# Half of the first layer's input transposed on VectorE instead of TensorE, with the fourth projection ahead of the last two queries

## The chip, the cores and the metric

The kernel runs on one core of a Trainium2 chip. The metric is the device time of one execution in microseconds (us). The engines that matter are TensorE (PE, with its weight loads as PEld), VectorE (DVE), ScalarE (ACT), GpSimd (POOL), and SyncE (SP), which here only issues DMAs. Each engine runs its own list of instructions in order, and they wait for each other through semaphores.

## The reference

Two graph-attention layers and a layer norm, for N = 2048 rows of D = 256, with a 0/1 matrix `adj` of 2048x2048:

```python
def _gat_layer(x, W, adj):
    proj = x @ W                         # W: 256 x 512
    Wh, Ws = jnp.split(proj, 2, axis=-1)
    scores = Wh @ Ws.T
    a = jax.nn.softmax(scores, axis=-1) * adj
    out = a @ Wh
    out = out + x
    return jax.nn.leaky_relu(out, NEG_SLOPE)
...
x = _layernorm(x + _L0_gnn_ref(x, adj, L0_gnn_W_stack), axis=-1)
```

All is float32.

## The kernel before

The rows lie in T = 16 tiles of 128. The kernel rewrites the scores as x M x^T, where M is the product of the two halves of W: `x @ M` gives the *queries*, and x transposed gives the *keys*. Everything that TensorE multiplies is split into a rounded high part and a rest (`_hi`, `_lo`), and three products stand for one.

Ahead of the first score phase of the first layer (l = 0 in the code) stands a preparation, written out by hand on every engine:

- `transpose_w`, `first_m_high`, `first_m_low`: M from W.
- `transpose_x(l, u)`, for u = 0 to 7: four PE transposes of 128x128 (two row tiles times two halves of D, K = 2) into the PSUM tile `tp`, from `x_all`. ScalarE rounds the result to `keys_hi` (`keys_round`, L393), VectorE takes the difference to `keys_lo` (`keys_rest`, L581) and frees the half of `tp` two steps on (`keys_split`).
- `project(l, v)`, for v = 0 to 7: Wh from keys and W, in the PSUM tile `pv`, 12 matmuls of 256 columns (L902 to L904). ScalarE and VectorE split it to `wh` (`wh_round` L398, `wh_rest` L588). v = 2 and 3 need the keys up to u = 3.
- `queries(l, n)`, for n = 0 to 3: 12 matmuls of 512 columns (L920 to L922), six for each half f of D, one in each of two banks of the PSUM tile `scores`. ScalarE copies f = 0 (`store_y`, L404), VectorE f = 1 (L596), to `yT`. n needs keys 2n and 2n + 1, and from n = 2 on the banks of n - 2.
- `score(l, s, b)`, for row tile s: 24 matmuls (L942 to L944) over all four banks of `scores`. The first one needs all keys, all of `yT`'s copies, and the low part of the tile's queries: ScalarE's `round_y` (L418), then GpSimd's `split_y` (L284).

VectorE then takes maxima (L601), ScalarE exponentials (L456), VectorE multiplies by `adj` (L623), and DMAs move 32-row quadrants of the result to `moved`, from which VectorE transposes 32x32 blocks (L640), so that `weigh` can multiply by `wh`. The steady loops of both layers take most of the time.

x is loaded by SP in three parts, `X_PARTS`: rows 0 to 511, 512 to 1023, and 1024 to 2047 (`load_x(2)`). All loads of the start stand in SP's queue in this order: W of layer l = 0 (two), x in three parts, half of W of l = 1, `adj` of tile 0, the second half of that W by quadrants of 32 columns (L235, packets of 128 B), `adj` of tile 1. GpSimd's part at the start is `split_wa` (high and low part of W's first half), and then one `split_y` for each row tile.

## Time and profile before

| | us |
|---|---|
| median of 3 runs | 425.54 |
| lowest, highest | 424.98, 426.27 |
| the profiled execution | 425.95 |
| its span in the profile | 423.9 |
| PE busy | 416.0 |
| DVE, POOL, ACT busy | 332.9, 236.1, 213.5 |

The span is what the profiler's records cover; the execution's own time is 2.05 us more. PE is busy in nearly all of the span. The other engines have idle time, so their sums say nothing by themselves; what counts is whether PE waits for them somewhere.

### The profile page before, as it was taken

What the parts mean: (1) busy time and instruction counts of PE and PEld (TensorE: products, weight loads), DVE (VectorE), ACT (ScalarE), POOL (GpSimd) and SP (SyncE); (2) the same over time, 40 slices, a digit from 0 to 9 for tenths busy, and PEclk for the clock granted to TensorE, in tenths of its full rate; (3) what the DMA queues carried; (4) which work ended last, traced back from release to release, by engine and by line L of the source; (5) the groups of instructions that cost most, each with busy time, mean ns of one, the idle gap of its engine ahead of it and who ended that gap; (6) DMA issues with size and microseconds to landing.
All of it is one profiled execution on the core that took longest, in us unless ns stands there. A gap on an engine that the chain in (4) does not pass through costs nothing.

```text
span 423.9 us, 8232 instructions
## 1 busy us (share of the span) xinstructions
PE 416.0 (98%) x2217; PEld 360.0 (85%) x2217; DVE 332.9 (79%) x629; ACT 213.5 (50%) x507; POOL 236.1 (56%) x273
## 2 busy tenths in 40 slices
PE   8999999999999999999999999999999999999994
PEld 7988888888888888888989888888888888888894
DVE  3645989887888888888655589998898989899865
ACT  3533646555454545456443355564646555555560
POOL 2110257756565656665550016786868777777672
PEclk9999999999999999999999999999999999999998
DMA  7902767676666666665420067776766666666401
GB/s 249 244 28 55 207 202 209 200 199 192 198 191 198 188 197 188 192 194 171 113 87 0 24 199 225 202 209 197 218 207 205 196 209 189 211 182 215 141 12 37
DMA packets 37814, 71.86 MB, mean 170 GB/s; under 512 B 12960, under 2 KB 17824, under 8 KB 33696
## 3 DMA queue, kind: packets, MB, share of 16 engines
q1 hardware_dynamic: 31840, 63.47, 50.1%
q10 hardware_dynamic: 5952, 8.13, 7.4%
q8 instruction: 10, 0.16, 0.2%
q14 instruction: 12, 0.10, 0.1%
HBM read 36.96 MB, written 2.10 MB: 92 GB/s over the span
## 4 chain that ended last, share of the span: by engine, by line
PE 89%; DVE 4%; issue 2%; POOL 2%; ACT 1%; ACTq 1%; POOLq 0%; DVEq 0%
PE pv L976 26%; PE pv L988 13%; PE scores L942 13%; PE scores L943 13%; PE scores L944 13%; PE scores L922 2%; PE scores L920 2%; PE scores L921 2%; PE tp L884 2%; DVE bank_max L601 1%; POOL probsT_lo L292 1%; DVE probs L623 1%; PE pv L902 1%; PE tp L992 1%; ACT scores L456 1%
## 5 line engine op out<-in xcount | busy, mean ns | idle before, releaser
L292 POOL TENSOR_TENSOR probsT_lo<-probsT,probsT_hi 128x512 fp32r<-128x512 f32 x124 | 160.6, 1321 | 7.2 <-PE pv L988 4.1
L456 ACT ACTIVATE scores<-scores,neg_max 128x512 f32<-128x512 f32 x128 | 84.4, 659 | 98.5 <-DVE neg_max L606 98.5
L976 PE MATMUL pv<-wh,probsT_hi 128*128 128x512 f32 x496 | 117.8, 390 | 0.0
L976 PEld LDWEIGHTS pv<-wh,probsT_hi 128*128 128x128 f32 x496 | 92.9, 188 | 19.2
L623 DVE TENSOR_TENSOR probs<-scores,adj_sb 128x512 f32<-128x512 f32 x128 | 82.5, 685 | 25.7 <-ACT scores L456 25.7
L284 POOL TENSOR_TENSOR yT_lo<-yT,yT_hi 128x256 fp32r<-128x256 f32 x32 | 24.1, 753 | 140.2 <-ACT yT_hi L418 140.2
L942 PE MATMUL scores<-keys_hi,yT_hi 128*128 128x512 f32 x256 | 100.2, 391 | 0.6 <-DVE probs L623 0.6
L943 PE MATMUL scores<-keys_lo,yT_hi 128*128 128x512 f32 x256 | 100.0, 390 | 0.0
L944 PE MATMUL scores<-keys_hi,yT_lo 128*128 128x512 f32 x256 | 99.6, 389 | 0.0
L601 DVE TENSOR_REDUCE bank_max<-scores 128x1 f32<-128x512 f32 x128 | 86.6, 686 | 15.7 <-PE scores L944 14.3
L640 DVE STREAM_TRANSPOSE probsT<-moved 128x512 f32<-128x512 f32 x124 | 77.0, 678 | 0.1
L437 ACT CAST probsT_hi<-probsT 128x512 fp32r<-128x512 f32 x124 | 68.0, 618 | 2.5 <-DVE probsT L640 2.5
L988 PEld LDWEIGHTS pv<-wh,probsT_lo 128*128 128x128 f32 x512 | 65.6, 191 | 2.4
L988 PE MATMUL pv<-wh,probsT_lo 128*128 128x256 f32 x512 | 66.4, 283 | 0.0
L944 PEld LDWEIGHTS scores<-keys_hi,yT_lo 128*128 128x128 f32 x256 | 48.1, 188 | 10.3
L942 PEld LDWEIGHTS scores<-keys_hi,yT_hi 128*128 128x128 f32 x256 | 48.2, 188 | 10.0 <-issue 0.9
L943 PEld LDWEIGHTS scores<-keys_lo,yT_hi 128*128 128x128 f32 x256 | 48.2, 188 | 8.8
L418 ACT CAST yT_hi<-yT 128x256 fp32r (+1 forms) x32 | 13.0, 407 | 48.1 <-issue 29.1
L297 POOL TENSOR_TENSOR pv_lo<-pv_lo,x_all 128x256 f32<-128x256 f32 x31 | 23.0, 741 | 13.9 <-ACT pv_lo L426 13.8
L456 ACT ACTIVATION_READ_ACCUMULATOR scores<-scores,neg_max 128x1 f32 x128 | 26.1, 204 | 0.0
L426 ACT ACTIVATE pv_lo<-pv,inv_sum 128x256 f32<-128x256 f32 x31 | 14.6, 471 | 12.1 <-PE pv L988 9.8
L588 DVE TENSOR_TENSOR wh<-pv,wh 128x512 fp32r<-128x512 f32 x16 | 11.0, 687 | 12.2 <-ACT wh L398 12.2
(83 smaller groups left out, 364.6 us busy)
## 6 DMA issues: line engine op xcount, KB each, us to landing
adj_sb<-in_adj_dram SPq DMA_DIRECT2D x32, 1024.0 KB, 5.3
moved<-probs SPq DMA_DIRECT2D x372, 64.0 KB, 2.0
moved<-probs ACTq DMA_DIRECT2D x124, 64.0 KB, 2.8
out_dram<-normed SPq DMA_DIRECT2D x16, 128.0 KB, 4.9
x_all<-in_x_dram SPq DMA_DIRECT2D x2, 512.0 KB, 5.6
x_all<-in_x_dram SPq DMA_DIRECT2D x1, 1024.0 KB, 9.0
moved<-in_L_gnn_W_stack_dram SPq DMA_DIRECT2D x3, 256.0 KB, 3.5
moved<-in_L_gnn_W_stack_dram SPq DMA_DIRECT2D x4, 128.0 KB, 9.2
```

Of the source, the lines that this page charges most:

```text
L284: nc.gpsimd.tensor_tensor(yT_lo[:, b, :, :], yT[:, s, :, :], yT_hi[:, b, :, :].bitcast(F32), ALU.subtract).then_inc(yT_split, 1)
L292: nc.gpsimd.tensor_tensor(probsT_lo[:, j, :], probsT[:, j, :], probsT_hi[:, j, :].bitcast(F32), ALU.subtract).then_inc(probsT_split, 1)
L437: nc.scalar.copy(probsT_hi[:, j, :], probsT[:, j, :]).then_inc(probsT_hi_ready, 1)
L456: nc.scalar.activation(scores[:, c, :], scores[:, c, :], ACT.Exp, bias=neg_max[:, b:b + 1], accum_out=bank_sum[:, b, c:c + 1]).then_inc(ex ...
L601: nc.vector.tensor_reduce(bank_max[:, b, c:c + 1], scores[:, c, :], AX_X, ALU.max).then_inc(bank_max_ready, 1)
L623: nc.vector.tensor_tensor(kept, exps, allowed, ALU.mult).then_inc(masked, 1)
L640: nc.vector.transpose(probsT[:, j, :].rearrange("p (i a q) -> p a i q", i=JB, a=A), moved[:, b, :, (j // 2) * D:(j // 2 + 1) * D].rearrang ...
L942: nc.tensor.matmul(dst, yT_hi[:, b, k, :], hi, start=(k == 0), stop=False)
L943: nc.tensor.matmul(dst, yT_hi[:, b, k, :], lo, start=False, stop=False)
L944: mm = nc.tensor.matmul(dst, yT_lo[:, b, k, :], hi, start=False, stop=(k == K - 1))
L976: mm = nc.tensor.matmul(pv[:, b, :], hi, wh[:, m, :], start=m == 0, stop=False)
L988: mm = nc.tensor.matmul(pv[:, b, 0:D], lo, wh[:, m, 0:D], start=False, stop=m == T - 1)
```

## The change

- Rows 1024 to 2047 of x are loaded a second way for l = 0: eight DMAs bring 32x64 quadrants into `probsT`, not in use yet, and VectorE transposes their 32x32 blocks into `yT` with four instructions (`transpose_x0`). ScalarE and VectorE take the keys of u = 4 to 7 from there. The 16 PE transposes of u = 4 to 7 of l = 0 are gone.
- For that the split of D into K = 2 parts is by even and odd columns (d = 2p + k, before d = 128k + p) in W, M, the keys and layer l = 1's transposes, which read x with a stride of two.
- `load_x(2)`, still needed for the residual, is the last load of the start, and GpSimd waits for it ahead of its first `split_y`. W of l = 1 by quadrants stands ahead of the other half and of `adj`.
- `project(0, 3)`, with its `wh_round` and `wh_rest`, stands between queries(0, 1) and queries(0, 2), no longer behind queries(0, 3).

```diff
-    w_dram = W.rearrange("l (k p) c -> l p k c", p=P)
+    w_dram = W.rearrange("l (p k) c -> l p k c", k=K)
+    x0_quads_dram = x.rearrange("(n r) (q c) -> q r n c", r=BLK, c=2 * BLK)
...
+        x0_quads = [probsT[:, 2 * i:2 * i + 2, :].rearrange("p j n -> p (j n)") for i in range(2)]
...
+        def xT_part(l, u):
+            if u in BY_PE[l]:
+                return by_k(tp[:, u % 2, :]).rearrange("p k (t i) -> p k t i", t=2)
+            return yT[:, 2 * u:2 * u + 2, :, :].rearrange("p t k i -> p k t i")
...
-            load_x(2)
-            load_w(1, 0)
-            load_adj(0, 0)
+            for i in range(2):
+                for q in range(A):
+                    sp.dma_start(x0_quads[i][q * BLK:(q + 1) * BLK, :].rearrange("r (n c) -> r n c", c=2 * BLK),
+                                 x0_quads_dram[q][:, 4 * (8 + 4 * i):4 * (12 + 4 * i), :]
+                                 ).then_inc(x_quads_loaded[i], 16)
...
+            load_w(1, 0)
+            load_adj(0, 0)
             load_adj(1, 1)
+            load_x(2)
...
             split_wa(1)
+            pool.wait_ge(x_loaded[2], 16)
...
+                if l > 0 and u == 0:
+                    act.wait_ge(scores_ready, C * l * T)
...
+            def transpose_x(quads, tiles, e):
+
+                nc.vector.transpose(
+                    tiles[:, :, e, :].rearrange("p t (a r) -> p t a r", a=A),
+                    quads.rearrange("p (t a r e) -> p e t a r", a=A, r=BLK, e=K)[:, e, :, :, :]
+                ).then_inc(x_blocks_ready, 1)
+
+            def transpose_x0(i):
+                dve.wait_ge(x_quads_loaded[i], 16 * A)
+                for e in range(K):
+                    transpose_x(x0_quads[i], yT[:, 8 + 4 * i:12 + 4 * i, :, :], e)
...
             transpose_x(0, 3)
             queries(0, 0)
-            transpose_x(0, 4)
-            transpose_x(0, 5)
             project(0, 2)
-            transpose_x(0, 6)
-            transpose_x(0, 7)
             queries(0, 1)
+            project(0, 3)
             queries(0, 2)
             queries(0, 3)
             for l in range(L):
-                project(l, 3)
+                if l > 0:
+                    project(l, 3)
                 score(l, 0, 0)
```

On SP, the loads at the start stood so before; `moved` takes W, `x_all` the rows of x:

```order
1 L205 DMA moved<-in_L_gnn_W_stack_dram 128x2x256 x2
2 L201 DMA x_all<-in_x_dram 128x4x256 x2
3 L201 DMA x_all<-in_x_dram 128x8x256
4 L205 DMA moved<-in_L_gnn_W_stack_dram 128x2x256
5 L208 DMA adj_sb<-in_adj_dram 128x2048
6 L235 DMA moved<-in_L_gnn_W_stack_dram 32x32x32 x4
7 L208 DMA adj_sb<-in_adj_dram 128x2048
```

And now:

```order
1 L234 DMA moved<-in_L_gnn_W_stack_dram 128x2x256 x2
2 L230 DMA x_all<-in_x_dram 128x4x256 x2
3 L262 DMA probsT<-in_x_dram 32x16x64 x8
4 L266 DMA moved<-in_L_gnn_W_stack_dram 32x32x32 x4
5 L234 DMA moved<-in_L_gnn_W_stack_dram 128x2x256
6 L237 DMA adj_sb<-in_adj_dram 128x2048 x2
7 L230 DMA x_all<-in_x_dram 128x8x256
```

The eight loads of quadrants are new, and the plain load of rows 1024 to 2047 moved from third row to last.

On VectorE, from the keys of u = 3 to the first maxima, before:

```order
8 L581 TENSOR_TENSOR keys_lo<-tp,keys_hi 128x2x256 [waits keys_hi_ready]
9 L596 COPY yT<-scores 128x4x128 [waits y_ready]
10 L581 TENSOR_TENSOR keys_lo<-tp,keys_hi 128x2x256 [waits keys_hi_ready] x2
11 L588 TENSOR_TENSOR wh<-pv,wh 128x2x256 [waits wh_hi_ready]
12 L581 TENSOR_TENSOR keys_lo<-tp,keys_hi 128x2x256 [waits keys_hi_ready] x2
13 L596 COPY yT<-scores 128x4x128 [waits y_ready]
14 L566 STREAM_TRANSPOSE moved<-moved 128x512 [waits w1_quads_loaded]
```

And now:

```order
8 L636 TENSOR_TENSOR keys_lo<-tp,keys_hi 128x2x256 [waits keys_hi_ready]
9 L619 STREAM_TRANSPOSE yT<-probsT 128x4x128 [waits x_quads_loaded0]
10 L619 STREAM_TRANSPOSE yT<-probsT 128x4x128
11 L650 COPY yT<-scores 128x4x128 [waits y_ready]
12 L642 TENSOR_TENSOR wh<-pv,wh 128x2x256 [waits wh_hi_ready]
13 L636 TENSOR_TENSOR keys_lo<-yT,keys_hi 128x2x256 [waits keys_hi_ready] x2
14 L619 STREAM_TRANSPOSE yT<-probsT 128x4x128 [waits x_quads_loaded1]
15 L619 STREAM_TRANSPOSE yT<-probsT 128x4x128
16 L650 COPY yT<-scores 128x4x128 [waits y_ready]
17 L642 TENSOR_TENSOR wh<-pv,wh 128x2x256 [waits wh_hi_ready]
18 L636 TENSOR_TENSOR keys_lo<-yT,keys_hi 128x2x256 [waits keys_hi_ready] x2
19 L609 STREAM_TRANSPOSE moved<-moved 128x512 [waits w1_quads_loaded]
```

Four transposes and the `wh_rest` of the fourth projection moved into this piece.

On GpSimd, now, between the splits of W and the first split of the queries:

```order
12 L310 CAST wa_hi<-moved 128x512 [waits w_loaded0,consts_ready]
13 L312 TENSOR_TENSOR wa_lo<-moved,wa_hi 128x512 [waits wa_hi_ready]
14 L310 CAST wa_hi<-moved 128x512 [waits w_loaded2]
15 L312 TENSOR_TENSOR wa_lo<-moved,wa_hi 128x512 [waits wa_hi_ready]
16 L318 TENSOR_TENSOR yT_lo<-yT,yT_hi 128x256 [waits yT_hi_ready,x_loaded2]
```

The first `yT_lo` waits for `x_loaded2` too, which it did not before.

## Rows read from the trace of the kernel before

**Rows 1.** The page: PE's busy time, and the chain's shares by engine.

```profile
PE 416.0 (98%) x2217; PEld 360.0 (85%) x2217; DVE 332.9 (79%) x629; ACT 213.5 (50%) x507; POOL 236.1 (56%) x273
...
PE 89%; DVE 4%; issue 2%; POOL 2%; ACT 1%; ACTq 1%; POOLq 0%; DVEq 0%
```

**Rows 2.** The chain that ended last: start, length (us), engine, tile, line.

```profile
16.41 0.87 PE tp L884 x8
18.74 0.87 PE tp L884 x8
34.74 0.70 DVE bank_max L601
...
46.96 0.70 DVE probs L623
47.80 0.47 PE scores L942
```

**Rows 3.** Timeline, PE: start, length, line, out<-in, count; transposes, projections, queries, first score.

```profile
16.25 1.03 PE L884 MATMUL tp<-ident,x_all 128*128 128x128 f32 x8
17.04 0.38 PE L902 MATMUL pv<-wa_hi,keys_hi 128*128 128x256 f32 x1
...
18.57 1.04 PE L884 MATMUL tp<-ident,x_all 128*128 128x128 f32 x8
...
19.36 0.48 PE L920 MATMUL scores<-keys_hi,m_hi 128*128 128x512 f32 x1
...
27.64 0.28 PE L902 MATMUL pv<-wa_hi,keys_hi 128*128 128x256 f32 x1
...
29.07 0.39 PE L942 MATMUL scores<-keys_hi,yT_hi 128*128 128x512 f32 x1
```

**Rows 4.** Timeline, around keys of u = 3 and the last query.

```profile
14.48 0.68 DVE L581 TENSOR_TENSOR keys_lo<-tp,keys_hi 128x512 fp32r<-128x512 f32 x1
...
26.48 0.59 ACT L404 COPY yT<-scores 128x512 f32<-128x512 f32 x1 [2.13 <-PE scores L922]
...
26.96 0.41 ACT L418 CAST yT_hi<-yT 128x256 fp32r<-128x256 f32 x1
...
27.41 0.39 PE L922 MATMUL scores<-keys_hi,m_lo 128*128 128x512 f32 x1
27.44 0.74 POOL L284 TENSOR_TENSOR yT_lo<-yT,yT_hi 128x256 fp32r<-128x256 f32 x1 [12.84 <-ACT yT_hi L418]
...
27.84 0.69 DVE L596 COPY yT<-scores 128x512 f32<-128x512 f32 x1 [1.41 <-PE scores L922]
```

**Rows 5.** SP's issues, and landings of x, W of l = 1, w1, adj.

```profile
1.75 1.57 SPq L201 DMA_DIRECT2D x_all<-in_x_dram  x3
DMA to landing us min/median/max: 5.2/6.1/9.0
3.36 2.06 SPq L205 DMA_DIRECT2D moved<-in_L_gnn_W_stack_dram  x1
DMA to landing us min/median/max: 9.2/9.2/9.2
L235 SPq DMA_DIRECT2D moved<-in_L_gnn_W_stack_dram x2: 676/3309/5942, 9.8 to 15.8; - x2
DMA to landing us min/median/max: 3.6/6.0/8.4
16.55 1.62 SPq L208 DMA_DIRECT2D adj_sb<-in_adj_dram  x1
DMA to landing us min/median/max: 6.1/6.1/6.1
```

**Rows 6.** Windows: stretch, busy by engine, PEclk, DMA share, GB/s.

```profile
14.00:20.00 6.00, 6.00 (x42) 5.45 (x41) 3.75 (x7) 3.21 (x7) 0.60 (x1) 1.00 0.84 127
22.65:35.00 12.35, 12.35 (x63) 10.54 (x62) 7.10 (x12) 3.41 (x7) 1.84 (x2) 1.00 0.00 0
```

**Rows 7.** Groups by shape, and the strided transposes near the end.

```profile
L566 DVE STREAM_TRANSPOSE moved<-moved 128x512 f32<-128x512 f32 x2 | 1.4, 700 | 0.0
L571 DVE TENSOR_TENSOR probsT_lo<-moved,probsT_hi 128x512 fp32r<-128x512 f32 x2 | 1.3, 682 | 0.0
404.66 2.08 PE L953 MATMUL scores<-ident,probs 128*128 128x128 f32 x16
```

More of the change, by code:

```diff
@@ L38, in gat_resnorm_kernel @@
     X_PARTS = [(0, 4), (4, 8), (8, T)]
+    BY_PE = [list(range(U // 2)), list(range(U))]
     WARM_UP, STAY_WARM = 6, 3
@@ L162, in wT_raw, with by_mk, xT_count, x_blocks @@
             return pv[:, h, :] if l == 0 else moved[:, 1, 2 + h, :]
+        x0_quads = [probsT[:, 2 * i:2 * i + 2, :].rearrange("p j n -> p (j n)") for i in range(2)]
+        def by_mk(l, raw):
+            return raw.rearrange("p (m k n) -> p m k n" if l == 0 else "p (m n k) -> p m k n", m=K, k=K)
         m_halves = [scores[:, 0:2, 0:D], tp[:, 0, :].rearrange("p (k i) -> p k i", k=K)]
+        def xT_count(l, u):
+            return sum(len(BY_PE[i]) for i in range(l)) + BY_PE[l].index(u) + 1
+        def x_blocks(l, u):
+            return 2 * (u // 2 - 1)
+        def xT_part(l, u):
+            if u in BY_PE[l]:
+                return by_k(tp[:, u % 2, :]).rearrange("p k (t i) -> p k t i", t=2)
+            return yT[:, 2 * u:2 * u + 2, :, :].rearrange("p t k i -> p k t i")
+        def keys_part(keys, u):
+            return keys[:, :, pair_cols(u)].rearrange("p k (t i) -> p k t i", t=2)
         def y_bank(n, f):
@@ L384, in wT_round @@
                 hi, _ = wT(l, h)
[L385 removed]
+                nc.scalar.copy(hi.rearrange("p m (k n) -> p m k n", k=K),
+                               by_mk(l, wT_raw(l, h))).then_inc(wT_hi_ready, 1)
             def m_round(l):
@@ L504, in _ @@
             store_y(0, 0)
+            wh_round(0, 2)
             keys_round(0, 4)
             keys_round(0, 5)
-            wh_round(0, 2)
+            store_y(0, 1)
+            wh_round(0, 3)
             keys_round(0, 6)
             keys_round(0, 7)
-            store_y(0, 1)
             store_y(0, 2)
@@ L515, in _ @@
                 round_y(l, 0, 0)
-                wh_round(l, 3)
+                if l > 0:
+                    wh_round(l, 3)
                 if l == 0:
@@ L746, in _ @@
             keys_rest(0, 3)
+            transpose_x0(0)
             store_y(0, 0)
+            wh_rest(0, 2)
             keys_rest(0, 4)
             keys_rest(0, 5)
-            wh_rest(0, 2)
+            transpose_x0(1)
+            store_y(0, 1)
+            wh_rest(0, 3)
             keys_rest(0, 6)
             keys_rest(0, 7)
-            store_y(0, 1)
             transpose_w1(0)
@@ L759, in _ @@
                 last = l == L - 1
-                wh_rest(l, 3)
+                if l > 0:
+                    wh_rest(l, 3)
                 if l == 0:
```

26 lines of the change are left out of this document (15 added, 11 removed).

## The prediction

> **What bounds the kernel now.** I read the page first: PE is busy 98% of the span and holds 89% of the chain that ended last [rows 1]. So only work taken off PE, or an idle stretch of PE, can move the end. The change touches the stretch before the first score phase, so I then read the chain of waits there [rows 2]. It runs along PE through the two groups of eight transposes of x (0.87 us each on the chain), on to the end of score(0, 0), and first leaves PE at 34.74, when `maximum` of bank 3 starts. From there to 47.80 it is a chain of VectorE, ScalarE and DMA issues that hangs on the end of score(0, 0) and nothing earlier. The reader is to see this: whatever moves the start of score(0, 0), at 29.07 [rows 3], moves the end of the kernel by as much, unless something new stands in the way. The whole sum below is therefore the new start of score(0, 0).
>
> **Transposes taken off PE.** Before, queries(0, 0) gives way to transposes at 16.25 and project(0, 2) starts at 17.04; project ends at 18.57 and queries(0, 1) starts at 19.36 [rows 3]. Each group of eight costs 0.79, plus 0.10 of the 1.53 that project takes ahead of transposes against 1.43 elsewhere (29.07 - 27.64), and the same again after queries: about 1.8 in all. Project(0, 2) now starts at 16.25, and PE would run 1.43 (project), 2.72 (queries), 1.43, 2.72, 2.72 to 27.3. The 2.72 is (27.64 - 19.36 - 0.12)/3; the 0.12 is the slower first matmul after transposes. If nothing waited, score(0, 0) would start 1.8 earlier.
>
> **The cover that goes.** Score(0, 0) writes the banks that queries(0, 3) leaves its result in, and waits until VectorE has copied them. Before, project(0, 3) stood between the two. The last query matmul began at 27.41 and took 0.39, the copy started at 27.84 and took 0.69 [rows 4], so it was over at 28.53, 0.54 ahead of 29.07. Project(0, 3) now runs earlier and hides nothing here. From a start of queries(0, 3) to the end of its copy it is 2.88 + 0.04 + 0.69 = 3.61 (2.88 is 2.72 less one matmul's pace of 0.23, and 0.39 for the last one; 0.04 the step from 27.80 to 27.84); about 0.14 more passes before PE's first matmul, as at 47.80 after a VectorE instruction, whose mask ends at 47.66 [rows 2]. I take 3.75 where PE alone would need 2.72: about 1.0 of the 1.8 is given back. PE has no idle time of 1 us in the rows; the granted clock is 1.00 (the upper level, 2.4 GHz) in both stretches of [rows 6], and I count nothing for the clock.
>
> **VectorE's new work.** Four transposes of 128x512. The nearest rows are the block transposes of w1, 0.70 each [rows 7]; the new ones read with a stride of two elements. I take 0.70, and 0.67 to 0.75 as bounds. The first two follow `keys_rest(0, 3)`, which starts at 14.48 and takes 0.68 [rows 4], so 15.2 to 16.6; behind them waits the copy of the first query bank, which only queries(0, 2) at 21.8 needs. With project(0, 2) ending at 17.8, ScalarE rounds wh and then keys 4 and 5 (some 0.6 each), and VectorE follows to 20.5: 1.3 ahead of queries(0, 2). The second two run 20.5 to 21.9. Project(0, 3) runs 20.4 to 22.0; then come 0.6 for `wh_round`, 0.69 for `wh_rest` and two `keys_rest` of 0.68, which end at 24.65. Queries(0, 3) would be due at 24.55 and so waits until 24.7: 0.15 lost. Keys read from SBUF instead of PSUM cost the same: 0.682 for the difference from SBUF [rows 7]. Score(0, 0) can then start at 24.7 + 3.75 = 28.45, a gain of 0.62. ScalarE's store, the rounding (0.41) and GpSimd's `split_y` (0.74) are over at about 28.05 by the steps of [rows 4], which hides them.
>
> **Strided transposes, W, second layer.** x is now read with stride two into the weights of a transpose. `transpose_last` does that already: 16 in 2.08 [rows 7], against 8 in 1.03 without a stride [rows 3]. So nothing for the 48 that remain, and bounds of -0.1 and +0.2 over all. The casts of w1 with a stride, the changed dimension orders and ScalarE's new wait on `scores_ready` in the second layer (already met when the transposes behind it are) cost nothing. W is read as rows 2p and 2p+1 in pieces of 1 KB as before: nothing.
>
> **The DMA queue, and GpSimd's new wait.** SP issues everything in one queue. New in it are eight loads of x quadrants: 4096 packets of 256 B (32 rows x 16 x 8), 1 MB. The load of rows 1024 to 2047 in its plain form goes from fifth to last place, and GpSimd waits for it before `split_y(0, 0, 0)`. Behind that wait on GpSimd stands all its work of the layer, and PE needs its result for score(0, 0). So x's landing L sets a second bound: L + 0.07 + 0.74 + 0.14 = L + 0.95 (0.07 from ScalarE's end at 27.37 to 27.44).
>
> When does it land? The last transfer of the same queue before, adj of tile 1, landed at 16.55 + 6.1 = 22.65, and then the queue was empty [rows 5, 6]. All of that is still carried, in another order; added are the 4096 packets. The trace has no 256 B packets. Below lies the row of 4096 packets of 128 B (w1): W of l = 1 landed at 12.6 (3.36 + 9.2), the last w1 at 19.4 (15.8 + 3.6), and between them adj of tile 0 too, whose 1 MB I price like tile 1's, 22.65 - 19.4 = 3.25 [rows 5]. That leaves 3.6 us for 4096 packets, if cost goes by the packet. Above lies cost by the byte at the rate of the stretch in which the w1 packets moved, 127 GB/s [rows 6]: 8.3 us for 1.05 MB. Between them I go by packet and length. A 1 KB packet: 1024 of them between the landings of x's second and third parts, 8.36 and 11.8 [rows 5], is 3.44 us, so 54 ns on each of 16 engines; 128 B is 14 ns; on the line between, 256 B is 20 ns, 5.0 us in all. L = 27.65, bounds 26.2 and 31.0. The bound from L is then 28.6 (27.2 to 31.9), just over the 28.45 of the stores. I take 28.6.
>
> What speaks for a higher value: the engine share is 0.84 at 127 GB/s, so small packets keep the engines busy, and SP's issue of a small-packet load was held up to 5.94 us [rows 5], so the queue can run with holes. What speaks for a lower one: the same hold-up is already in the 22.65. Earlier needs in the queue are met: quadrants land about 11 and 14 to 17, needed at 15.2 and 20.5; w1 about 18 to 21, needed at 24.7; W of l = 1 and adj of tile 0 by 26, needed at 25 and 35.5.
>
> A page bears on the price. The Trainium skill (DMA: Bandwidth & Descriptors, Why small descriptors are slow) charges about 3 cycles beside the 8 beats of a 256 B descriptor. By that, 1 MB of them takes some 3.3 us (an estimate from that page's 435 GB/s times 11/8), L would be 26.0 and the sum would stop at the stores, 28.45.
>
> **Sum.** -1.8 (transposes) + 1.0 (bare store) + 0.15 (late keys) = -0.6; x's late landing gives back a further 0.15 or so. Score(0, 0) starts at 28.6 instead of 29.07: -0.45. The profiled execution, 425.95 with a span of 423.9, would become 425.5; it stands 0.4 above the median of the runs, so on the median 425.54 I forecast 425.1.
>
> **Rivals.**
> A. *The small packets gate GpSimd (slower).* L passes 28.1, and score(0, 0) starts later than before. By the byte, L = 31.0 gives score at 31.95: +2.9, 428.4. For: 127 GB/s and the hold-ups. Against: the packets of w1 are half as long and took 3.6 us net. The Trainium skill (same page, Specifications) asks for 512 B or more for line rate and names a read-modify-write below it, which would point here; the 127 GB/s agrees that small packets are slow, but not how 256 B would go. Chance of L over 28.1: 0.33, of L over 29.4 (slower by over 1.28, the 0.3% that a measurement of this kernel can tell): 0.17.
> B. *The transposes' time comes through.* If the score's wait for the last copy costs little and x lands by 26.5, up to 1.35 to 1.8 is gained: 423.7 to 424.2. Against: the wait is in the program and the copy lasts 0.69. 0.08.
> C. *VectorE falls behind.* Its transposes at 0.9 instead of 0.70, or quadrants landing past 15.5, push keys 6 and 7 and then queries(0, 3) back by 0.2 to 0.6: between 425.1 and 425.6, still no change. 0.12.
> D. *The forecast*: score(0, 0) between 28.4 and 29.0, 424.9 to 425.5. 0.47.
>
> **How the numbers follow.** D and C stay within 0.3% (0.59); of A's 0.33, 0.17 is over the 0.3% and 0.16 within. All of B's 0.08 gains over 1.28 us and counts as faster, and 0.02 of D for a gain behind the start that I don't see. So faster 0.10, same 0.73, slower 0.17. The range runs from 424.2 (B's near end) to 427.2 (L up to some 29.7), leaving out B's far part and A's worst: 2 in 10.
>
> **What would show it.** In the changed profile: transposes of `tp` before 30 us are 16, not 32. Between the last query matmul and the first score matmul PE is idle about 1 us, ended by VectorE's copy of `yT` or by GpSimd's `yT_lo`; which of the two decides between D and A. If GpSimd's `yT_lo` waits for a DMA rather than for ScalarE, x was last, and its start less 0.07 is L. The stretch from the start of score(0, 0) to that of score(0, 2), 18.7 before, should be unchanged; if it grew, the sum is wrong behind the start. Transposes on VectorE over 0.75, or queries(0, 2) waiting, would break the VectorE part. The prediction fails if L is above 29.4, or if the later chain moves on its own by more than 1 us.

## The result: slower by 0.52%, and the profile after

| | before | changed |
|---|---|---|
| median of the runs, us | 425.49 (8 runs, 424.98 to 426.27) | 427.54 (8 runs, 426.86 to 429.42) |
| ratio | 1 | 1.0052 (1.0037 to 1.0067) |
| profiled execution, its own time, us | 425.95 | 428.24 |
| its span, us | 423.9 | 426.3 |
| score(0, 0) starts at | 29.07 | 30.25 |

The forecast was 425.1 with a range of 424.2 to 427.2. The time lies above that range: the change costs 2.05 us on the medians, 2.4 us of span between the two profiled executions.

The page of the changed kernel, PE's busy time and the chain's shares, as in [rows 1]:

```profile
PE 415.3 (97%) x2201; PEld 358.5 (84%) x2201; DVE 338.8 (79%) x633; ACT 213.7 (50%) x507; POOL 236.6 (56%) x273
...
PE 88%; DVE 4%; POOL 2%; issue 2%; DMA 1%; ACT 1%; ACTq 1%; SPq 0%; POOLq 0%; DVEq 0%
```

PE has 16 matmuls fewer and is busy 0.7 us less, yet the span grew. So PE now waits about 3 us more than before. New on the chain is a DMA (1%).

**Where it waits.** The timeline of SP's queue in the changed kernel (start, length, line, tiles, count), which answers to [rows 5]:

```profile
0.74 1.35 SPq L234 DMA_DIRECT2D moved<-in_L_gnn_W_stack_dram  x2
2.13 1.15 SPq L230 DMA_DIRECT2D x_all<-in_x_dram  x2
3.33 8.75 SPq L262 DMA_DIRECT2D probsT<-in_x_dram  x8
12.12 3.29 SPq L266 DMA_DIRECT2D moved<-in_L_gnn_W_stack_dram  x4
15.45 0.68 SPq L234 DMA_DIRECT2D moved<-in_L_gnn_W_stack_dram  x1
16.17 1.07 SPq L237 DMA_DIRECT2D adj_sb<-in_adj_dram  x2
17.28 0.43 SPq L230 DMA_DIRECT2D x_all<-in_x_dram  x1
```

The first x load is issued at 2.13; before it was 1.75 [rows 5], because the two loads of W ahead of it, now rows 2p and 2p + 1 of W for partition p, take 1.35 to issue. The eight quadrant loads hold SP's queue for 8.75. The last issue is x's third part, at 17.28. The page's part on DMAs gives its landing 11.3 after that, at 28.6:

```profile
x_all<-in_x_dram SPq DMA_DIRECT2D x1, 1024.0 KB, 11.3
```

The timeline of the changed kernel on the other engines, which answers to [rows 3] and [rows 4]:

```profile
8.51 1.23 PE L942 MATMUL tp<-ident,x_all 128*128 128x128 f32 x8 [0.99 <-DMA x_all<-in_x_dram]
16.24 1.29 DVE L619 STREAM_TRANSPOSE yT<-probsT 128x512 f32<-128x512 f32 x2
20.34 2.38 DVE L636 TENSOR_TENSOR keys_lo<-yT,keys_hi 128x512 fp32r<-128x512 f32 x2
20.43 1.74 POOL L312 TENSOR_TENSOR wa_lo<-moved,wa_hi 128x512 fp32r<-128x512 f32 x1
26.36 0.50 PE L978 MATMUL scores<-keys_hi,m_hi 128*128 128x512 f32 x1 [0.36 <-DVE keys_lo L636]
28.98 0.39 PE L980 MATMUL scores<-keys_hi,m_lo 128*128 128x512 f32 x1
29.08 0.73 POOL L318 TENSOR_TENSOR yT_lo<-yT,yT_hi 128x256 fp32r<-128x256 f32 x1 [6.91 <-ACT yT_hi L459]
29.41 0.69 DVE L650 COPY yT<-scores 128x512 f32<-128x512 f32 x1 [1.29 <-PE scores L980]
30.25 0.47 PE L1000 MATMUL scores<-keys_hi,yT_hi 128*128 128x512 f32 x1 [0.88 <-DVE yT L650]
```

The reader is to see three things. PE's first transpose of x starts at 8.51 after a wait of 0.99 for the load (7.56 before). The two `keys_lo` of u = 4 and 5, which GpSimd's split of W's second half (`wa_lo`) runs beside, take 2.38 for two, where two take 1.27 a little later. One by one it is the second alone that is slow, by instruction 681 and 1780 ns:

```profile
L636 DVE TENSOR_TENSOR keys_lo<-yT,keys_hi x2: 681/1230/1780, 20.3 to 20.9; 128x512 fp32r<-128x512 f32 x2
```

And the bare copy is there as forecast: PE idles 0.88 ahead of score(0, 0), ended by VectorE's copy of `yT`.

**Stretch by stretch.** The windows of the changed kernel (stretch, its length, then busy time and count of PE, PEld, DVE, ACT, POOL, the granted clock, DMA share, GB/s): from score(0, 0) to the first value matmul (line 1034); the second layer's transposes of x, queries and projections up to score(1, 0); from there to that layer's first value matmul; the rest.

```profile
30.25:53.96 23.71, 23.71 (x132) 20.83 (x133) 18.10 (x32) 10.49 (x28) 3.10 (x4) 1.00 0.43 114
197.06:234.36 37.30, 37.30 (x225) 33.37 (x224) 22.01 (x39) 16.89 (x35) 14.46 (x13) 1.00 0.29 86
234.36:258.42 24.06, 22.66 (x122) 19.43 (x121) 16.44 (x30) 11.37 (x28) 3.64 (x5) 1.00 0.42 112
258.42:426.30 167.88, 162.05 (x857) 140.00 (x855) 143.23 (x285) 87.91 (x212) 121.12 (x159) 0.99 0.61 178
```

The same windows of the kernel before:

```profile
29.07:53.36 24.29, 24.03 (x135) 20.75 (x133) 17.45 (x32) 12.82 (x31) 3.89 (x5) 1.00 0.43 117
196.45:233.33 36.88, 36.88 (x226) 33.03 (x225) 21.98 (x39) 16.84 (x35) 14.43 (x13) 1.00 0.28 87
233.33:256.04 22.71, 22.41 (x123) 19.36 (x121) 16.45 (x30) 11.47 (x28) 3.77 (x5) 1.00 0.44 123
256.04:423.90 167.86, 162.05 (x857) 139.99 (x855) 142.27 (x285) 87.72 (x212) 120.79 (x159) 0.99 0.59 178
```

The clock is 1.00 in all of the first three and equal in the last, so it plays no part. The 2.40 us are: score(0, 0) 1.18 later; the first layer's first stretch 0.58 shorter; 0.01 in the loop between; 0.42 in the second layer's transposes; **1.35 between score(1, 0) and the first value matmul of the second layer**, where the diff changes nothing; 0.02 in the rest. The largest item is one that no step of the prediction had.

**The chain in that stretch.** The chain that ended last, from `maximum` of the last bank of tile 0 to the rounding of `wh` (start, length, what), changed kernel:

```profile
240.95 1.61 ACT scores L497 x5
...
242.59 0.48 ACTq L512
...
243.77 0.70 DVE probs L677
244.47 1.23 ACTq L512
...
245.73 0.87 ACTq L512
...
246.64 0.60 ACT wh L439
```

The kernel before:

```profile
239.91 1.61 ACT scores L456 x5
...
241.56 0.48 ACTq L471
...
242.72 0.70 DVE probs L623
243.43 0.14 ACTq L471
243.56 0.04 issue
243.60 0.60 ACTq L471
...
244.25 0.59 ACT wh L398
```

Both start with the same five exponentials. Then ScalarE issues the third and fourth of its DMAs of `probs`: 0.74 on the chain before, 2.10 now. The rounding of `wh` stands behind them in ScalarE's order, and through it VectorE and PE. So two DMA *issues* became 1.36 slower, and that is the 1.35.

### The profile page after: what moved, and what is told of

The parts are those of the page before. It is cut to its first block, busy times and chain, and to the rows that moved or that the text cites. A ratio compares the mean times of both kernels' runs of the same rounds, so it can differ in the third digit from the quotient of the medians.

```text
span 426.3 us, 8213 instructions
## 1 busy us (share of the span) xinstructions
PE 415.3 (97%) x2201; PEld 358.5 (84%) x2201; DVE 338.8 (79%) x633; ACT 213.7 (50%) x507; POOL 236.6 (56%) x273
## 4 chain that ended last, share of the span: by engine, by line
PE 88%; DVE 4%; POOL 2%; issue 2%; DMA 1%; ACT 1%; ACTq 1%; SPq 0%; POOLq 0%; DVEq 0%
PE pv L1034 26%; PE scores L1000 13%; PE scores L1001 13%; PE scores L1002 13%; PE pv L1046 13%; DMA x_all<-in_x_dram 1%; PE tp L942 1%; PE scores L978 1%; PE scores L980 1%; PE pv L960 1%; PE scores L979 1%; PE pv L962 1%; PE pv L961 1%; POOL probsT_lo L326 1%; DVE keys_lo L636 1%
## 5 line engine op out<-in xcount | busy, mean ns | idle before, releaser
L467 ACT ACTIVATE pv_lo<-pv,inv_sum 128x256 f32<-128x256 f32 x31 | 14.6, 472 | 12.1 <-PE pv L1046 9.9
## 6 DMA issues: line engine op xcount, KB each, us to landing
x_all<-in_x_dram SPq DMA_DIRECT2D x1, 1024.0 KB, 11.3
```

## The experiments

The theory after the result had these parts. (1) x's first part lands late because small packets of the quadrants come right behind it in the queue, and because W's issues take longer. (2) The keys of u = 4 and 5 are late because GpSimd works beside VectorE, and GpSimd's wait for x can hold score(0, 0). (3) Weight loads with a stride of two are slower. (4) Something makes ScalarE's issues in the second layer slow. The rivals for (4) were: the quadrants' 4096 packets somehow leave the queues slower; GpSimd's or the stride's shifted times do it; or a load of PE's own instructions from memory meets the issues, and its place moved because PE's program is 16 transposes shorter.

All runs side by side. The first columns are starts in one profiled execution each (us): PE's first transpose of x, queries(0, 0), score(0, 0). Then the lengths of the three stretches above, the span, and the ratio to the kernel before of the same chip.

| kernel | first transpose | queries(0,0) | score(0,0) | stretch 1 | transposes, 2nd layer | stretch 2 | span | ratio (95%) |
|---|---|---|---|---|---|---|---|---|
| before | 7.56 | 13.41 | 29.07 | 24.29 | 36.88 | 22.71 | 423.9 | 1 |
| changed | 8.51 | 14.63 | 30.25 | 23.71 | 37.30 | 24.06 | 426.3 | 1.0052 (1.0037 to 1.0067) |
| e1 | 8.64 | 14.74 | 30.95 | 23.72 | 37.30 | 23.74 | 426.7 | 1.0054 (1.0032 to 1.0076) |
| e2 | 7.65 | 13.66 | 29.53 | 23.85 | 37.30 | 22.71 | 424.4 | 1.0029 (1.0016 to 1.0043) |
| e3 | 7.64 | 13.66 | 28.78 | 23.67 | 37.30 | 23.80 | 424.5 | 1.0038 (1.0024 to 1.0053) |
| e4 | 7.80 | 13.90 | 28.96 | 23.77 | 37.30 | 23.45 | 424.5 | 1.0039 (1.0027 to 1.0051) |
| e5 | 9.05 | 15.16 | 30.28 | 23.71 | 37.30 | 23.71 | 426.0 | 1.0046 (1.0025 to 1.0066) |
| e6 | 9.23 | 15.35 | 30.98 | 23.67 | 36.87 | 24.14 | 426.7 | 1.0041 (1.0024 to 1.0058) |
| e7 | 7.11 | 13.02 | 28.69 | 23.87 | 36.88 | 22.73 | 423.1 | 1.0001 (0.9992 to 1.0011) |
| e8 | 7.34 | 13.45 | 28.57 | 23.72 | 36.91 | 24.06 | 424.2 | 1.0018 (1.0004 to 1.0032) |
| e9 | 8.14 | 14.26 | 30.46 | 23.90 | 37.30 | 22.70 | 426.5 | 1.0055 (1.0037 to 1.0073) |
| e10 | 7.46 | 13.32 | 28.98 | 23.64 | 36.88 | 22.72 | 423.2 | 0.9997 (0.9989 to 1.0006) |
| e11 | 8.53 | 14.63 | 29.75 | 23.72 | 36.91 | 22.73 | 424.1 | 0.9999 (0.9989 to 1.0010) |
| e12 | 7.68 | 13.79 | 28.34 | 23.64 | 36.92 | 22.73 | 422.6 | 0.9978 (0.9968 to 0.9987) |

Two things are read from the table as a whole. The stretches fall into groups: the second layer's transposes take 36.87 to 36.92 or 37.30, and stretch 2 takes 22.70 to 22.73 or 23.45 to 24.14, with nothing between. The first column wanders by over a microsecond between kernels that load alike. Even in the three that load x as before and without a stride (before, e7, e10) it goes from 7.11 to 7.56. And the runs of kernels of the changed kind scatter more: the changed kernel's 15 (with e1) lie between 426.10 and 429.53, the 26 of the kernel before that stood beside e1 between 424.64 and 426.36. So one profile does not stand for all executions of its kernel.

### e1: the changed kernel once more

No edit. It gives a second profile and further runs.

> The changed kernel as it is, profiled a second time. In its first profile four things stood against the kernel before: (1) x's first part landed at 8.4 us instead of 6.95, so that PE's first transposes of x waited and queries(0, 0) began 1.2 us later; (2) the keys of u = 4 and 5 took VectorE 1.19 us each instead of 0.68 while GpSimd split the second layer's W (0.5 us on queries(0, 3)); (3) the transposes with a stride of two took 0.12 us apiece on PE instead of 0.11 (0.5 us for 48); (4) ScalarE's two last issues of moves in the second layer's first step took 2.60 us instead of 1.25, which put the second layer's third score phase 1.35 us later. If (1) to (3) belong to the program they show again within 0.2 us; if one is chance it goes. I expect (1), (2) and (3) again and (4) gone: 427.0 to 427.8 median, score(0, 0) at 30.2 +- 0.3. Rival: (1) is chance of where the queue stood, and the second profile has x's first part at 7 us and score(0, 0) at 29.2.

Median 428.63 (7 runs, 426.10 to 429.53). Of the four things expected, the late landing of x and the slower strided transposes came again, and so did stretch 2 with 23.74, a microsecond over before, against the expectation. The slow `keys_lo` did not. Score(0, 0) starts 0.70 later than in the first profile, for another reason. The timeline of e1:

```profile
30.03 2.01 POOL L318 TENSOR_TENSOR yT_lo<-yT,yT_hi 128x256 fp32r<-128x256 f32 x2 [6.45 <-ACT yT_hi L459]
30.95 0.50 PE L1000 MATMUL scores<-keys_hi,yT_hi 128*128 128x512 f32 x1 [1.97 <-POOL yT_lo L318]
```

PE now waits for GpSimd's `yT_lo`, and GpSimd starts only at 30.03, although the first rounding it needs was over at 28.56: it had waited for x's third part, which landed at 29.9 here. So the prediction's rival A, the DMA that gates GpSimd, does decide in some executions. In this one GpSimd's split of W came later (22.29), not beside `keys_lo`, and the two `keys_lo` took 1.28.

### e2: the stride alone, on the kernel before

Only the split of D into even and odd columns: W's layout, its readers, and the strided read of x. The quadrants, the waits and the order stay as they were.

```diff
-    w_dram = W.rearrange("l (k p) c -> l p k c", p=P)
+    w_dram = W.rearrange("l (p k) c -> l p k c", k=K)
...
-                                                 x_all[:, l, 2 * u + i, k * P:(k + 1) * P], ident[:])
+                                                 x_all[:, l, 2 * u + i, :].rearrange("p (q k) -> p k q", k=K)[:, k, :], ident[:])
```

> The kernel before with the split of D into even and odd columns alone: W read as rows 2p and 2p+1, every transpose of x on PE reading with a stride of two; no quadrants, no new order. If the stride costs 0.0115 us for each of 64 transposes: +0.7 us (426.2), and score(0, 0) at 29.4. If the late landing of x's first part comes from the new way of loading W: +1.2 more, 427.4, with the first transposes of x waiting to 8.5. If neither costs (the prediction's step): 425.5. I expect 426.2.

Median 426.58, 1.0029 (1.0016 to 1.0043): slower, by 1.0 us between the medians and by 0.5 between the profiled executions. The part that the prediction priced at nothing costs about a fifth (by the profiles) to a half (by the ratios) of the whole loss. Its groups by shape show why. Weight loads of the transposes in the second layer in e2 (line, op, tile, count, busy in us and mean ns):

```profile
L888 PEld LDWEIGHTS tp<-ident,x_all 128*128 128x128 f32 x32 | 4.3, 207 | 0.1
```

Each load of a strided x tile as weights takes 207 ns, and eight transposes 0.96 on PE where they took 0.87. In the second layer that is 0.42 for 32 (0.013 each). In the first layer 32 more sit ahead of score(0, 0): queries(0, 0) starts 6.01 after the first transpose where it was 5.85, and score(0, 0) 15.87 after queries(0, 0) where it was 15.66, together 0.37. SP's two W issues take 1.34 (0.96 before) and x's first part starts 0.38 later, but the first transpose only 0.09, since PE has M to do until then. Stretch 2 is unchanged at 22.71: the stride is not what slowed it.

### e3: W of the second half ahead of the quadrants

```diff
             load_x(1)
+            load_w(1, 0)
             for i in range(2):
...
-            load_w(1, 0)
             load_adj(0, 0)
```

> The changed kernel with the load of the second layer's W (the half that GpSimd splits) moved from behind the small packets to right behind x's second part. Theory: GpSimd then splits W near 10 us, away from VectorE's keys of u = 4 and 5, which fall from 1.19 to about 0.68 us each; queries(0, 3) no longer waits for long: score(0, 0) 0.4 to 0.5 us earlier, 0.4 us in all. And if the small packets right behind x's parts are what delays x's first part (rival: the number of packets in the queue does), the 256 KB of large packets between may give back part of the 1.2 us as well: then up to 1.5 us, 426.0. If VectorE's slow keys come from reading yT and not from GpSimd, nothing changes: 427.5.

Median 426.91 (1.0038). In the profile the first transpose starts at 7.64, 0.87 earlier than in the changed kernel, GpSimd splits W at 11.28, far from `keys_lo`, whose pair takes 1.28, and score(0, 0) starts at 28.78. From queries(0, 0) to score(0, 0) it is **15.12**, against 15.62 in the changed kernel. So a collision of GpSimd's split with `keys_lo` costs 0.50. Stretch 2 stays long at 23.80. The profiled execution took 426.46 itself; the other runs reach up to 429.77, so the early landing seen here does not come in all of them.

### e4: project(0, 3) back behind the queries

```diff
             queries(0, 1)
-            project(0, 3)
             queries(0, 2)
...
-                if l > 0:
-                    project(l, 3)
+                project(l, 3)
                 score(l, 0, 0)
```

and its `wh_round` and `wh_rest` on ScalarE and VectorE likewise.

> The changed kernel with project(0, 3) and its splits back behind queries(0, 3). It covers the last copy of the queries again, so the 0.9 us of PE idle time ahead of score(0, 0) goes, but queries(0, 2) comes 1.4 us sooner, and the keys of u = 4 and 5 (split until 22.7 in the changed kernel, due then near 21.7) and of u = 6 and 7 may be late. By the prediction's reasoning on the bare copy: 0.9 gained, 0.5 to 1.5 lost to the keys: -0.4 to +0.6, so 427.1 to 428.1. If the project's place were free, the whole 0.9 would show: 426.6.

Median 427.25 (1.0039). Now the copy has its cover again, and the landing of x sets the start. Timeline of e4:

```profile
28.18 0.73 POOL L318 TENSOR_TENSOR yT_lo<-yT,yT_hi 128x256 fp32r<-128x256 f32 x1 [5.44 <-DMA x_all<-in_x_dram]
28.96 0.50 PE L996 MATMUL scores<-keys_hi,yT_hi 128*128 128x512 f32 x1 [0.37 <-POOL yT_lo L318]
```

The releaser is named: the load of x, at 28.1. From landing to score it is 0.85, near the prediction's L + 0.95. It is 15.06 after queries(0, 0) here; moving the projection back alone gains little, because the next wait is right behind.

### e5: GpSimd's wait for x behind the first steps

```diff
             split_wa(1)
-            pool.wait_ge(x_loaded[2], 16)
             for l in range(L):
...
+                if l == 0:
+                    pool.wait_ge(x_loaded[2], 16)
                 with pool.Fori(2, T // 2 - 1) as u:
```

> The changed kernel with GpSimd's wait for x's third part moved from ahead of its first split of the queries to behind the third score phase, before its loop, where that part is first near use. In the changed kernel's two profiles the part landed at 28.6 and 29.9 us; the first time it did not hold GpSimd, the second time it held score(0, 0) from 29.9 to 30.95. Theory A: the wait costs 1 us in about half of the executions and is behind the wide spread (426.1 to 429.5): now the median falls 0.5 to 1 us to some 427.0 and the slowest runs go. Rival: the spread and the excess come from the moves' issues in the second layer alone: median unchanged, 427.5 to 428.

Median 427.11 (1.0046). x's third part landed at 30.3, the latest of all profiles, and score(0, 0) started at 30.28, 15.12 after queries(0, 0). With the wait in its old place, 30.3 would have given 31.2 or so, an estimate from e4's 0.85 between landing and score. The wait is out of the way; that the start is at 30.28 all the same comes from x's first part: PE's first transpose was at 9.05.

### e6: the second layer without the stride

The first layer keeps even and odd columns, the second goes back to blocks of 128.

```diff
-    w_dram = W.rearrange("l (p k) c -> l p k c", k=K)
+    w_dram = [W[0].rearrange("(p k) c -> p k c", k=K), W[1].rearrange("(k p) c -> p k c", k=K)]
...
-                                                 x_all[:, l, 2 * u + i, :].rearrange("p (q k) -> p k q", k=K)[:, k, :], ident[:])
+                                                 x_all[:, l, 2 * u + i, :].rearrange("p (q k) -> p k q" if l == 0 else "p (k q) -> p k q",
+                                                                                  k=K)[:, k, :], ident[:])
```

> The changed kernel with the second layer's split of D back to halves of 128: its W is read in rows k*128 + p and its 32 transposes of x read without a stride; the first layer as changed. Stride theory (0.013 us per transpose): the stretch from the second layer's first transposes to its first score, 37.30 us in all four kernels with the stride and 36.88 before, goes back to 36.88, 0.4 us less in all. If something else in the layer (casts with other orders of dimensions) made it 37.30, it stays.

Median 427.09 (1.0041). The same group of weight loads in the second layer, in e6:

```profile
L942 PEld LDWEIGHTS tp<-ident,x_all 128*128 128x128 f32 x32 | 3.6, 140 | 0.1
```

140 ns instead of 207, the transposes' stretch is back at 36.87, and stretch 2 is 24.14. The price of the stride is shown from both sides (e2 puts it in, e6 takes it out), 0.43 in this layer; and the stretch that follows doesn't care. The span is 426.7 because this execution had the latest first landing of all (first transpose at 9.23).

### e7: the quadrants alone, unused, on the kernel before

```diff
             load_adj(1, 1)
+            for i in range(2):
+                for q in range(A):
+                    sp.dma_start(probsT[...], x0_quads_dram[q][...]).then_inc(x_quads_loaded[i], 16)
```

VectorE waits for them ahead of its first transpose of `probs`. Everything else is as before, so 1 MB more is loaded than needed.

> The kernel before with the eight loads of x's quadrants put last in the queue of the start; nothing uses what they bring. They are over long before anything else needs the queue. In the kernel before and with the stride alone, the second layer's stretch from its first score to its first weighing of values is 22.71 us and ScalarE's third and fourth issue of moves take 1.25 us together; in the four kernels with the quadrants it is 23.45 to 24.06, and 2.0 to 2.6 us. Theory: it is the number of packets that went through the queue before which sets where an issue stalls (4096 more here), so this kernel shows 23.5 to 24.1 too and loses about 1 us: 426.5, though its start is that of before. Rival: the later stretch is slower because of what the new order does at the start, or by chance: then 22.71, and 425.5.

Median 425.55, 1.0001 (0.9992 to 1.0011): the same time. Stretch 2 is 22.73. The 4096 packets of 256 B by themselves cost nothing when they stand last in the queue, and they don't slow ScalarE's issues 200 us later. That rival falls. It was the theory of the expectation.

### e8: e3, e5 and e6 together

```diff
             load_x(1)
+            load_w(1, 0)
             for i in range(2):
...
-            pool.wait_ge(x_loaded[2], 16)
...
+                if l == 0:
+                    pool.wait_ge(x_loaded[2], 16)
```

and e6's two edits.

> The changed kernel with three mends: the second layer's W loaded behind x's second part (as in the run with W early, whose score(0, 0) stood at 28.78), GpSimd's wait late, and halves of 128 in the second layer. Expected: score(0, 0) at 28.8, 0.4 us less in the second layer; the stall of the moves' issues in the second layer stays (+1.0). 428 - 1.2 to 1.5 - 0.4 = 426.0 to 426.4, still not faster than before. If the stall is not tied to the packets, 425.2.

Median 426.17 (1.0018, 1.0004 to 1.0032): a real gain on the changed kernel, still slower than before. Its profile adds up: score(0, 0) at 28.57 (0.50 earlier than before), stretch 1 0.57 shorter, stretch 2 1.35 longer, span 0.3 longer. All that is left of the loss is stretch 2. The DMA view by queue (packets, MB, share of the 16 engines) of e8, window 240 to 244, in which ScalarE and SP issue the moves:

```profile
q8 instruction: 1, 0.02, 2.4%
```

A packet of a queue of kind "instruction" lies in there; it starts at 241.7. The changed kernel has one that starts at 243.7 (window 243 to 247), amid the moves, which ScalarE and SP begin to issue at 242.5. The kernel before has it at 236.4 (window 236 to 240), during score(1, 0) and ahead of its moves, which begin at 241.5:

```profile
q8 instruction: 1, 0.02, 2.4%
```

```profile
q8 instruction: 1, 0.02, 1.4%
```

### e9: the changed kernel with 16 small matmuls

I take this queue for the one that loads PE's own instructions. To move that load and nothing else, PE's program gets back the length it lost: 16 matmuls on zeros of 16 columns of weights behind the warm-up (which is cut from six to four so that PE is not later), each with its weight load.

```diff
-    WARM_UP, STAY_WARM = 6, 3
+    WARM_UP, STAY_WARM, PAD = 4, 3, 16
...
+            for _ in range(PAD):
+                nc.tensor.matmul(tp[0:16, 0, 0:64], wh[:, 0, 0:16], wh[:, 0, 0:64], start=True, stop=True)
```

> The changed kernel with 16 small matmuls (16 weight columns, 64 columns) behind the warm-up at the start and two warm-up matmuls fewer, so that PE's program is again as long as before the change. In the kernels with 2217 PE matmuls a 16 KB packet of instructions is loaded at about 39 us, in the middle of the first layer's first moves, and at 237; in those with 2201 at 44 to 46, and at 243 to 245, in the middle of the second layer's first moves, where ScalarE's issues take 2.0 to 2.7 us instead of 1.25. Theory F (PE's instruction load stalls the issues it meets): here the loads are back at 39 to 41 and 237 to 239, the second layer's stretch from first score to first weighing falls from 24.0 to 22.7, and the first layer's rises from 23.7 to 24.0 (+-0.3): 0.5 to 1.0 us less in all, some 426.8. Rival G (the order of the loads at the start does it): stretches as in the changed kernel, 23.7 and 24.0.

The instruction packet starts at 240.1, ahead of the moves, which begin at 242.9; in the changed kernel it was at 243.7. (The expectation puts all these packets some 0.6 too late, which changes nothing in its argument.) The timeline of the changed kernel, then of e9:

```profile
244.00 2.60 ACTq L512 DMA_DIRECT2D moved<-probs  x2
```

```profile
244.40 1.26 ACTq L512 DMA_DIRECT2D moved<-probs  x2
...
300.60 0.60 ACT L484 ACTIVATE normed<-resid,shift,inv_std 128x256 f32<-128x256 f32 x1 [2.92 <-DMA out_dram<-normed]
```

The two issues take 1.26 again and stretch 2 is 22.70: 1.36 less than in the changed kernel, by an edit that touches only PE's program near its start. **But the time did not follow**: median 428.14 (6 runs), 1.0055, no better than e1 and the changed kernel. In this profile I find where it went: score(0, 0) was held by GpSimd (30.46, after the landing of x at 29.5); stretch 1 is 0.19 longer, with the first layer's packet now at 40.6, among ScalarE's first moves, whose last two issues take 2.12 instead of 1.26; and the last part took 169.04, 1.16 more than the 167.9 of all other profiles. There, ScalarE waited 2.92 for a write of the output to land (0.80 in the changed kernel, where it cost nothing), and GpSimd's split and PE behind it. That this happens in most of e9's runs isn't shown; it is one profile. So e9 shows the mechanism in the trace, and fails to show its worth in the median.

### e10: the kernel before with the same 16 matmuls

The same edit, on the kernel before.

```diff
-    WARM_UP, STAY_WARM = 6, 3
+    WARM_UP, STAY_WARM, PAD = 4, 3, 16
```

> The kernel before with the same 16 small matmuls and two warm-ups fewer. Theory F: PE's program is 32 instructions longer, so the loads come earlier, at about 33 and 231 us, ahead of both layers' first moves; the first layer's stretch falls from 24.3 (23.9 in two other kernels) to 23.7, the second's stays 22.7: 425.55 - 0.2 to 0.6 = 425.1. Rival G: nothing moves, 425.5. Should the colder start cost PE anything, the first transposes of x begin later than 7.6.

Median 425.21, 0.9997 (0.9989 to 1.0006). Here the packet moved from 38.4, in the midst of the first layer's moves, to 34.3, ahead of them. ScalarE's issues of the first layer's moves, before and in e10 (the first issue of 0.59 is left out of both):

```profile
37.98 1.99 ACTq L471 DMA_DIRECT2D moved<-probs  x1
40.01 1.51 ACTq L471 DMA_DIRECT2D moved<-probs  x2
```

```profile
37.88 0.85 ACTq L471 DMA_DIRECT2D moved<-probs  x1
38.77 1.25 ACTq L471 DMA_DIRECT2D moved<-probs  x2
```

Stretch 1 fell from 24.29 to 23.64, about the length that it has in the changed kernel (23.71). So the kernel before paid this price in its *first* layer, the changed one in its second. The medians differ by 0.26, and the interval holds zero, so the 0.65 between these two profiles is not the price of every execution: stretch 1 is 23.87 in e7, with the packet at 38.1.

### e11: e8 with 32 small matmuls

e8, and `PAD` of 32 with three warm-up matmuls.

```diff
-    WARM_UP, STAY_WARM = 6, 3
+    WARM_UP, STAY_WARM, PAD = 3, 3, 32
```

> The combined kernel (W early, GpSimd's wait late, halves of 128 in the second layer) with 32 small matmuls and three warm-ups fewer. Theory F: the loads come ahead of the first moves of both layers; score(0, 0) at 28.6, first stretch 23.7, second 22.7 instead of 24.06: 1.3 us less than the combined kernel, 426.17 - 1.3 = 424.9, which would be 0.15% faster than the kernel before. Rival G: 426.2.

Median 425.48 (12 runs), 0.9999 (0.9989 to 1.0010), where e8 was at 426.17. The packets start at 35.4 and 234.1, ahead of the moves in both layers; stretch 2 is 22.73, 1.33 less than in e8. The medians differ by 0.69, of which 0.22 is also between the two medians of the kernel before that stood beside them (425.69 and 425.47); that leaves 0.47, and the ratios differ by 0.19%, some 0.8 us. X's first part landed late in this profile (first transpose at 8.53, 1.19 later than in e8's). So here the runs agree in direction with what moving the instruction load gives in the trace, 1.33, and show a part of its size.

### e12: e11 with project(0, 3) back

```diff
             queries(0, 1)
-            project(0, 3)
             queries(0, 2)
```

as in e4, on e11.

> The same with project(0, 3) back behind queries(0, 3). In the run with the project back alone, its queries(0, 2) and (0, 3) waited 0.1 and 0.3 us for keys, the projection then covered the last copy, and only x's third part (28.1) held score(0, 0) to 28.96. With that wait gone, score(0, 0) should stand at 27.9 to 28.2, 0.5 us ahead of the run with the projection early: 424.4. If the keys are what holds PE in either order, 424.9.

Median 424.76, **0.9978 (0.9968 to 0.9987)**: the only kernel faster than the one before, by 0.22%. Score(0, 0) comes 14.55 after queries(0, 0), 0.57 less than in e11, because the projection covers VectorE's copy, and, other than in e4, GpSimd's wait for x no longer stands right behind. Against the 15.66 of before that is 1.11. Against e10, which has small matmuls too (16, where e12 has 32), it is 0.45 on the medians: about what the transposes on VectorE bring with the other losses taken away as far as these edits do it.

## Why the prediction failed, point by point

**Score(0, 0): 28.6 forecast, 30.25 measured.** By its own steps:

- *x's first part unaffected ("W is read as rows 2p and 2p+1 ...: nothing")*: failed. PE's first transpose started 0.95 later. In e2, with the slow W issues but no quadrants, the part landed at 7.23; in e3, e8 and e12, with the second W load between x and the quadrants, at 7.03, 7.33 and 7.63; with the quadrants right behind it, in six profiles, between 7.73 and 9.23. That points to small packets right behind the load as the greater part. It is not shown: e11, with W between, landed at 8.53, and e12's 7.63 is close to the 7.73 of e4, so something else decides too.
- *Strided transposes cost nothing*: failed. 0.20 in the first layer (16 at 0.0125; e2's 32 cost 0.37 in one layer and 0.42 in the other), within the 0.27 by which queries(0, 0) came later after the first transpose, and 0.42 in the second. The reasoning had set the 2.08 of 16 strided transposes against twice the 1.03 of eight [rows 3, 7]. That length of a merged row holds the tail of the last one: the chain's 0.87 for eight [rows 2] was the pace, and 16 without a stride are some 1.9. The +0.2 bound for all 48 was passed threefold.
- *Keys 4 and 5 as by the row of 0.68*: failed by 0.43 to 0.50. GpSimd's split of W (`wa_lo`) was over by 14.6 before (27.44 less 12.84 of idle time [rows 4]); now it was due just when VectorE made `keys_lo` from two operands in SBUF. Side by side the pair took 2.38 and the split 1.74, apart 1.28 and 1.29 (e1, e3). The expectation of e1 has the 2.38 as 1.19 each; it is 0.68 for the first, 1.78 for the second, which started at 20.94 and could not end before GpSimd's split did, at 22.17. The same pair stands in e6 (0.68 and 1.78, the split 1.81). The Trainium skill (SBUF — State Buffer, SBUF: two separate sides) has VectorE and GpSimd share a port pair: when VectorE's instruction has two SBUF inputs and GpSimd's reads SBUF, the one that starts first holds the pair for its whole instruction and the other is blocked. The trace agrees: the first `keys_lo` ran at its normal 0.68 while GpSimd's split, begun beside it, grew from 1.29 to 1.74, and the second waited for the split.
- *The bare copy, +1.0*: right in kind and nearly in size. Queries(0, 3) to score(0, 0) was 3.89 (26.36 to 30.25), forecast 3.75. *The VectorE transposes, 0.70 each*: 0.65.
- *Landing of x's third part, L = 27.65*: too early. 28.6 in the first profile, 27.3 to 30.3 in all of the changed kind, 29.3 in the mean of the six that load in the changed order (the changed kernel, e1, e4, e5, e6, e9): the 4096 packets cost 6.7 rather than 5.0 over the 22.65 of before. It did not hold score(0, 0) in the profile that was first seen; it did in e1, e4 and e9.

Counted from the 15.19 forecast between queries(0, 0) and score(0, 0), the collision is 0.43, and 0.95 + 0.27 + 0.43 is 1.65, the whole difference. The order itself did what was said: in e3, e5, e8 and e11, where neither collision decides, queries(0, 0) to score(0, 0) is 15.12 in all four, 0.54 less than before; the forecast was 15.19.

**"The stretch from score(0, 0) to score(0, 2) unchanged"**: it was 18.25 (30.25 to 48.50), down from 18.73. **"The prediction fails ... if the later chain moves on its own by more than 1 us"**: it did, by 1.35, in the second layer. This is the step that was missing: that a shorter program of PE moves the points at which its instructions are loaded, and that such a load makes a DMA issue that it meets slower. In seven profiles with the packet within the second layer's moves (it starts at 241.7 to 244.5) ScalarE's two issues took 2.00 to 2.67; in the seven others (before, e2, e7, e9 to e12), with the packet at 232.7 to 240.1, 1.25 or 1.26. The first layer says the same with other kernels: in the four with the packet at 38.1 to 40.6 (before, e2, e7, e9) ScalarE's four issues took 3.64 to 4.18 in all, in the ten others 2.77 to 2.80. e7 takes the packets of the quadrants off the list of suspects, e2 the stride, e9 and e11 turn it off with the changed load order in place. The Trainium skill (Advanced Engine Details and Errata, ISA Cache) gives instruction cache lines of 16 KB, 256 instructions each; the changed kernel's page agrees with ten packets of this queue for 0.16 MB. The 16 transposes that went, with their weight loads, are 32 instructions, an eighth of 256. In what way the load holds an issue up, the records don't show.

**The sum** in the profiled executions: +1.22 for x's first part and the stride, +0.50 for the collision, -0.54 for the order, so +1.18 at score(0, 0); -0.58 in stretch 1, where the first layer's moves no longer meet an instruction load (what meeting one costs varies: the stretch is 24.29 in before, 23.85 to 23.90 in e2, e7 and e9); +0.42 stride; +1.35 load in the second layer; 0.03 elsewhere: 2.40.

**The rivals.** A named the cause of a slower kernel in part: the small packets cost through GpSimd's wait in some executions, and it seems at x's first part, where it did not look. C (VectorE behind) came true through a neighbour, GpSimd, that it didn't name. B and D did not come. A chance of 0.17 for slower was too small for a change with a new load order, a new access pattern and a new wait at once; each was priced near zero from rows that measured something a little else.

**Open**: why x's first part lands at 7.0 in one kernel's profile and 8.5 in another's with the same queue; which share of the spread of 426.1 to 429.5 comes from that, from L, and from output writes such as e9's; and why e9's median does not show what its stretch 2 gained.

## What to carry to other kernels

Price a changed load order by what lands first, not only by what lands last: small packets right behind the load that the whole kernel waits for may cost more than they do at the end of the queue, where e7 had them for nothing. Before trusting a time far behind the edit, compare the lengths of equal stretches in both traces; if one grew where nothing was changed, look at the issue times and at instruction loads, which move with the length of a program, and shift them by a few idle instructions to test it. And before work is moved to another engine, list what its neighbours do in the new place: the move was worth 0.54 us by itself, or 1.11 with the fourth projection left where it was (e12), and lost it to three side effects.

## What the runs showed of the hardware

- Two DMA issues of ScalarE in the second layer take 1.25 when no instruction load is near, and 2.00 to 2.67 when a 16 KB packet of the instruction queue that follows PE's program falls among them; SP's twelve in the same stretch 7.48 or 7.49, and 8.34 to 8.94.
- A 128x128 f32 weight load that reads with a stride of two elements takes 207 ns instead of 140, and a transpose by matmul 0.12 us instead of 0.109 in pace.
- Two loads of 128 partitions with two rows of 1 KB each took 1.35 to issue when the rows lie together in memory (2p, 2p + 1), 0.96 when they lie 128 rows apart.
- A 128x512 subtraction of two SBUF operands on VectorE that came up while GpSimd's subtraction ran took 1.78 instead of 0.68 and ended behind it; GpSimd's, begun 0.09 after another such one of VectorE, took 1.74 instead of 1.29. With VectorE's block transposes or copies beside it (e1, at 22.3) GpSimd's stayed at 1.29.
